# Self-attention stage: the odd bias terms of step 0's second tile made and summed on GpSimd

## What was changed

For step 0 alone, the terms of the second tile are split. Even terms stay as they were, now all through buffer 0. Odd terms are made by GpSimd itself with a `tensor_scalar`, and summed by GpSimd with a `tensor_tensor` into `odd_sum`, which lies in the room of step 1's sum. At the end one more DMA addition puts `odd_sum` into the sum. VectorE no longer makes the odd terms, and waits for that last addition before it begins step 1's sum, which is written over `odd_sum`. The chain of additions of step 0 has 17 members instead of 32.

```diff
-CHAINED_FIRST = HID
+CHAINED_FIRST = HID // 2 + 1
+MADE_FIRST = HID // 2
...
+        odd_sum = sums[:, 1, BY_DMA]
...
             def sa_terms():
+                pool.wait_ge(coef_set, 1)
+                pool.wait_ge(dist_ld, 16)
                 for n in range(HID):
...
-                    pool.wait_ge(made, n + 1)
-                    add(n, 0, relu[:, n % 2, BY_DMA])
+                    if n % 2 == 0:
+                        pool.wait_ge(made, n // 2 + 1)
+                        add(n // 2, 0, relu[:, 0, BY_DMA])
+                    else:
+                        to = odd_sum if n == 1 else relu[:, 1, BY_DMA]
+                        if n > 3:
+                            pool.wait_ge(odd_added, n // 2 - 1)
+                        nc.gpsimd.tensor_scalar(to, dist[:, 0, BY_DMA], knot[:, n:n + 1], slope[:, n:n + 1],
+                                                ALU.max, ALU.mult).then_inc(odd_made, 1)
+                        pool.wait_ge(odd_made, n // 2 + 1)
+                        if n > 1:
+                            nc.gpsimd.tensor_tensor(odd_sum, odd_sum, to, ALU.add).then_inc(odd_added, 1)
                     if b < B - 1 and i == 2 * SG - 1:
                         root(b, FT)
+                pool.wait_ge(odd_added, HID // 2 - 1)
+                add(HID // 2, 0, odd_sum)
...
             def sa_term(n):
-                if n >= 2:
+                if n % 2 == 0:
                     for i in range(2):
-                        dve.wait_ge(added[i], 16 * (n - 1))
-                make_term(n, n % 2, dist[:, 0])
+                        dve.wait_ge(added[i], 16 * (n // 2))
+                    make_term(n, 0, dist[:, 0])
...
                     if p == 0 and k == 0 and more:
                         dve.wait_ge(dist_ld, 16 * (s + 2))
+                        if s == 0:
+                            for i in range(2):
+                                dve.wait_ge(added[i], 16 * CHAINED_FIRST)
                         begin_sum(s + 1, slot)
```

More of the change, by code:

```diff
@@ L181, in build @@
         added = sems("added0", "added1")
+        (odd_made, odd_added) = sems("odd_made", "odd_added")
         (multiplied, product_copied, product_st) = sems("multiplied", "product_copied", "product_st")
@@ L334, in pair @@
                 elif p == 4 and s < STEPS - 2:
-                    sp.wait_ge(made, HID * (s + 1) + 1)
+                    sp.wait_ge(made, MADE_FIRST + s * HID + 1)
                     sp.wait_ge(relu_done, HID * (s + 1))
@@ L455, in pair @@
                         add(CHAINED_FIRST + s * CHAINED, (s + 1) % 2, maskb)
-                    pool.wait_ge(made, (s + 1) * HID + u + 1)
+                    pool.wait_ge(made, MADE_FIRST + s * HID + u + 1)
                     add(CHAINED_FIRST + s * CHAINED + u + 1, (s + 1) % 2, relu[:, u % 2, BY_DMA])
```

## What the kernel has to compute

```python
hbias = jax.nn.relu(dist[..., None] @ Wth + bth)      # 32 hidden units
qs_bias = (hbias @ Wto + bto)[..., 0]
logits = jnp.einsum('btnh,bfnh->bnft', k, q)
logits = logits + bias + qs_bias[:, None]
w = jax.nn.softmax(logits, axis=-1)
```

## Baseline

| what | value |
|---|---|
| time, median of 3 | 3778.02 us |
| profiled execution, time / span | 3781.75 us / 3780.0 us |
| TensorE (PE) busy | 3627.7 us (96%) |
| VectorE (DVE) busy | 3248.0 us (86%) |
| ScalarE (ACT) busy | 2829.1 us (75%) |
| GpSimd (POOL) busy | 982.6 us (26%) |
| stretch 100 to 200 us: DVE busy in each 20 us | 19.52, 15.78, 16.00, 18.35, 13.31 us |
| the same stretch: PE busy | 16.30, 16.27, 16.64, 18.67, 14.05 us |
| the same stretch: POOL busy | 6.24, 5.86, 4.68, 7.96, 5.59 us |

### Profiler output for the unedited kernel

The page is one execution under the profiler, slowest core; times in us unless marked ns, Lnnn a source line. Parts: engine busy times, 40 slices in busy tenths (PEclk is TensorE's granted clock), DMA queues, the critical chain, the costliest instruction groups (busy, mean ns, idle before and its releaser), DMA issues. The chain is left out here.

```text
span 3780.0 us, 80895 instructions
## 1 busy us (share of the span) xinstructions
PE 3627.7 (96%) x32332; PEld 3364.3 (89%) x32332; DVE 3248.0 (86%) x5418; ACT 2829.1 (75%) x4467; POOL 982.6 (26%) x1100
## 2 busy tenths in 40 slices
PE   5889999999999999999999999999999999999977
PEld 4779999999999999999999999999999999999954
DVE  6889889898898899988898899899898998995447
ACT  4667878778787878788787778788788878786521
POOL 1332222222222322322222223223222322220000
PEclk7789999999999999999999999999999999999979
DMA  7888878878787878878787778878787878772000
GB/s 185 167 164 170 152 146 164 154 150 165 151 160 151 160 147 162 154 152 162 150 163 155 151 154 154 156 154 159 155 159 157 154 159 152 138 147 41 10 28 17
DMA packets 236326, 541.67 MB, mean 143 GB/s; under 512 B 27952, under 2 KB 89904, under 8 KB 235952
## 3 DMA queue, kind: packets, MB, share of 16 engines
q0 software_dynamic: 151776, 432.06, 63.5%
q1 hardware_dynamic: 84176, 104.44, 9.2%
HBM read 99.15 MB, written 5.24 MB: 28 GB/s over the span
## 5 line engine op out<-in xcount | busy, mean ns | idle before, releaser
L430 POOL DMA_DIRECT2D sums<-relu x1024 | 906.8, 934 | 2366.8 <-DVE relu L956 1551.9
L839 ACT ACTIVATE probT<-banks 128x512 f32<-128x512 f32 (+1 forms) x2048 | 940.3, 516 | 632.6 <-PE banks L471 632.2
L636 PE MATMUL banks<-ctxT,qk_sb 128*128 128x400 f32 (+1 forms) x6144 | 1250.7, 352 | 4.7 <-DVE nmA L1150 3.8
L636 PEld LDWEIGHTS banks<-ctxT,qk_sb 128*128 128x128 f32 x6144 | 1091.2, 189 | 8.1 <-DVE nmA L1150 5.1
L471 PE MATMUL banks<-ident,prob 128*128 128x128 f32 (+1 forms) x6848 | 958.7, 279 | 21.3 <-ACT product L813 6.4
L951 DVE SCALAR_TENSOR_TENSOR sums<-relu,slope,sums 128x1601 f32<-128x1601 f32 x497 | 932.8, 1877 | 0.0
L1150 DVE CUSTOM_DVE_ANT_0 prob<-banks,sums 128x1200 f32<-128x1200 f32 x512 | 719.4, 1405 | 219.7 <-PE banks L636 132.6
L828 ACT ACTIVATE prob<-prob,nm 128x1601 f32<-128x1601 f32 x512 | 840.2, 1641 | 78.7 <-DVE nm L1150 76.1
L471 PEld LDWEIGHTS banks<-ident,prob 128*128 128x128 f32 (+1 forms) x6848 | 787.9, 142 | 120.7 <-issue 46.5
L785 ACT ACTIVATE relu<-dist,neg_knot 128x1601 f32<-128x1601 f32 x512 | 841.1, 1644 | 44.3 <-DVE sums L951 34.0
L671 PE MATMUL banks<-probT,value 128*64 128x128 f32 (+1 forms) x13312 | 784.0, 275 | 17.2 <-DVE xcur L1107 17.0
(11 more groups left out here) (149 smaller groups left out, 1946.2 us busy)
## 6 DMA issues: line engine op xcount, KB each, us to landing
sums<-relu POOLq DMA_DIRECT2D x512, 400.5 KB, 5.7
sums<-relu POOLq DMA_DIRECT2D x512, 400.0 KB, 4.2
dist<-in_fside SPq DMA_DIRECT2D x16, 1601.0 KB, 9.1
wpair<-products SPq DMA_DIRECT2D x128, 128.0 KB, 2.7
maskb<-in_mask SPq DMA_DIRECT2D x16, 800.5 KB, 5.9
ctxT_in<-in_ctxT SPq DMA_DIRECT2D x16, 800.5 KB, 5.9
wpair<-in_wv SPq DMA_DIRECT2D x128, 64.0 KB, 3.4
wo<-in_wo SPq DMA_DIRECT2D x256, 32.0 KB, 3.0
```

The costliest lines, as they stand in the source:

```text
L430: nc.gpsimd.dma_start(sums[:, parity, BY_DMA, lo:hi], buf[:, lo:hi], accum_op=ALU.add).then_inc(added[i], 16)
L636: last = mat(psum[:, 3 * c + i, 0:z - a], qk_sb[:, parity, qp, k % 2, (k // 2) * P:(k // 2 + 1) * P].bitcast(F32R), ctxT[:, s % 2, cp, a:z ...
L839: last = fun(probT[0:m, (u - 1) % 2, ts[0]:ts[-1] + 1, :], psum[0:m, 4 + g % 2, 0:len(ts) * P].rearrange("p (t q) -> p t q", q=P), ACT.Copy)
```

## Measured

Slower: a run takes 1.7% more time than it did.

The kernel with the change takes 3844.96 us (median of 4 runs, 3841.79 to 3846.67) against 3779.05 us before, measured on the same chips. The ratio is 1.0174, with a 95% interval of 1.0157 to 1.0192.

What follows compares the result with a forecast made beforehand. The prediction took VectorE to bound the self-attention stage, TensorE close behind and setting the time afterwards. It summed 22 us saved - 16 of meetings - 3 of last wait = 3 us gained, 3775 us, range 3762 to 3791.

Steps and rivals of the forecast that it cites:

- VectorE bounds the stage, and what the stage loses reaches the end nearly whole: Self-attention stage: VectorE is the bound, TensorE close behind; TensorE sets the time afterwards, so stage gains or losses nearly all remain.
- Saved on VectorE, 17 us of makings and most of 12.6 us of waits for a buffer: Self-attention stage: 16 makings at about 1.1 us and most DMA buffer waits leave VectorE, at most 29 us.
- About 7 us of that turned into waits for TensorE, 22 us left: Self-attention stage: about a quarter of the at most 29 us saved becomes longer VectorE waits for TensorE, leaving 22 us.
- VectorE and GpSimd shut each other out: Self-attention stage: a tiny GpSimd operation took 2.78 us instead of 1.26 meeting a VectorE addition; the reverse was expected too.
- The price of a meeting, 1 us for each odd term, 16 us in all: Self-attention stage: VectorE meets GpSimd once per odd term, about 1 us on average; GpSimd making 2 us, addition 3.5 us.
- The wait for the last addition, 3 us: Before step 1's sum: last DMA addition lands about 258 us, the sum would begin at 255.2, so 3 us lost.
- The way named for a slower kernel: Every wide GpSimd addition holds VectorE 2.5 us instead of 1: 40 us loss against 22, about 3795 us; slower by over 0.2%: 0.27.

Runs made afterwards that it cites:

- 800 columns: The change with GpSimd's odd makings (except the first) and all its additions on 800 of 1601 columns, rest left out: 3786.82 us, ratio 1.0019.

## Afterwards

### Why the prediction was wrong

The main cause of the measured outcome is that GpSimd's wide makings and additions kept VectorE's operations from SBUF to SBUF waiting while they ran, in a stage that VectorE bounds. They lengthened unchanged VectorE operations by 91.2 us in the stage, and with GpSimd's operations cut from 1601 to 8 columns, everything else kept, the 66 us lost became 10 us gained.

The prediction forecast 3775 us in a range of 3762 to 3791 us; the kernel took 3844.96 us. Point by point:

- **VectorE bounds the stage, and what the stage loses reaches the end nearly whole: right.** The beginning of step 1's sum on VectorE, which marks the end of the stage, moved by 65.2 us and the span by 64.8 us.
- **Saved on VectorE, 17 us of makings and most of 12.6 us of waits for a buffer: right.** VectorE made 16 terms fewer at 1.1 us, and the waits for a buffer are gone after.
- **About 7 us of that turned into waits for TensorE, 22 us left: too hopeful by some 8 us.** With GpSimd's operations on 8 columns the stage ended only 14.2 us earlier. In that run VectorE waited 45.7 us for TensorE up to the beginning of step 1's sum, against 35.8 before, which is 9.9 us more and not 7, and 3.9 us of the waits for a buffer stayed.
- **VectorE and GpSimd shut each other out: right in kind.** The prediction read it from a tiny GpSimd operation that a VectorE addition held up, and expected the reverse too, which the kernel after shows: four maskings that took 1.14 us before took 10.73 us beside a making and an addition of GpSimd.
- **The price of a meeting, 1 us for each odd term, 16 us in all: this is the step that failed.** It was 91.2 us over 16 odd terms, 5.7 us each. Two sizes went wrong. First, the prediction estimated a GpSimd making at 2 us from VectorE's 1.1 nearly doubled; it took 6.42 us, nearly six times as long. The addition at 3.5 us was right (3.58, with a mean of 3.7). GpSimd's wide operations fill 159.5 us of the stage (97.5 + 6.4 + 55.6), not some 85 us. Second, it counted one meeting a term with an average rest. Making and addition stand back to back with 0.08 us between them, and the four queries that VectorE masks in turn met both. The making was the dearer half: with GpSimd making the odd terms and the DMAs adding them the kernel lost 46.6 us (45.5 us of lengthening, and 16.6 us of longer waits for a buffer that the change doesn't have), with GpSimd only adding them it lost 11.5 us (13.1 us of lengthening). Both together lengthen VectorE by 32.6 us more than the two alone. The timeline suggests why: an addition alone mostly runs while VectorE reads TensorE's banks, as from 119.97 to 123.58 with the sum alone, where VectorE read them from 120.19 to 122.86; a making takes up that stretch, and the addition behind it falls on VectorE's work in SBUF. No run tried that order by itself.
- **The wait for the last addition, 3 us: too small.** It was 7.41 us. From the last even making (to 301.39) to the landing of the last DMA addition (320.40) it took 19.0 us instead of the 15 us predicted, as the making in between took 7.07 instead of 2 us. With makings of 4.35 us, at 800 columns, the wait was 2.6 us.

The sum with the measured terms: 91.2 lengthened - 17.8 makings - 12.6 of buffer waits within the stage + 7.4 last wait = 68.2 us, against 65.2 us measured at the beginning of step 1's sum. The difference of 3.0 us is covered by VectorE's waits for TensorE and for the norm, which are 3.5 us shorter in all (36.6 against 40.1 us). TensorE's granted clock was lower in the stage, a mean of 0.67 against 0.76 over 150 to 200 us, but it was back at 0.81 there when GpSimd's operations were narrow, and VectorE did not wait longer for TensorE than before: it came with the loss and was no cause of its own.

The way named for a slower kernel, an addition that holds VectorE for 2.5 us, was the right mechanism and less than half the size: 40 us, where 91.2 were measured. Its sum was also a little off: 3778 + 40 - 22 is 3796 us and not 3795, and 3799 with the 3 us of the last wait, all of it above the range, which ended at 3791. The rows read from the profile before had no wide GpSimd operation, so the making's 2 us were a guess, and the range did not carry the chance that it was three times that.

### What to carry to other kernels

Idle time of GpSimd is not free while VectorE is the bound: in this kernel each wide GpSimd operation on SBUF took most or all of its length out of the time in which VectorE could run its operations from SBUF to SBUF. Count how long GpSimd will be at work on SBUF, operation by operation, and lay that against the gaps between such VectorE operations, not against GpSimd's idle share. A trace gives this away by unchanged instructions that take longer without being idle; shrinking the suspected operations to a few columns, with all operations and waits kept, tells it from a cost of order in one run.

### What the runs showed of the hardware that was not expected

- GpSimd's `tensor_scalar` with two operations and two per-partition scalars (128x1601, fp32) took 6.42 us, more than its two-input `tensor_tensor` at 3.58 us. On 800 columns they took 3.77 and 2.00 us on average, on 8 columns mostly 1.05 and 0.20 us. Estimated from the widest and the narrowest: (6.42 - 1.05) / 1593 = 3.4 ns a column for the making and (3.58 - 0.20) / 1593 = 2.1 ns for the addition. VectorE's making of the same width is 1.11 us. The Trainium skill, page "GPSIMD Engine Reference", section "4.1 Engine selection", puts two-input work at about twice VectorE's time, which agrees (3.58 against 1.88 us), and one-input work at roughly line rate, which this making does not: the measurement decides.
- VectorE operations were let in at different moments. One that makes a term, with one SBUF input, was held to about the end of GpSimd's operation: the making that started at 143.20 ended at 147.60, 0.86 us after GpSimd's addition (to 146.74), and takes 1.11 us by itself. An addition with two SBUF inputs got in earlier, still while GpSimd's making was on record: it started at 139.74 and ended at 143.28, only 0.20 us after the making (136.66 to 143.08), though it takes 1.87 us by itself. Behind a GpSimd addition it was held nearly to the end: with the sum alone on GpSimd it ended at 233.39, 1.69 us after the addition (to 231.70). So it is something in the making that ends early; what was not tried. GpSimd's recorded ends are rough, so these differences are estimates.

The timeline of the kernel after, first VectorE, then GpSimd; the last two rows are those of the kernel with the sum alone on GpSimd:

```profile
139.74 3.54 DVE L970 SCALAR_TENSOR_TENSOR sums<-relu,slope,sums 128x1601 f32<-128x1601 f32 x1
143.20 4.40 DVE L975 TENSOR_SCALAR relu<-dist,knot,slope 128x1601 f32<-128x1601 f32 x1
...
136.66 6.42 POOL L452 TENSOR_SCALAR relu<-dist,knot,slope 128x1601 f32<-128x1601 f32 x1
143.16 3.58 POOL L456 TENSOR_TENSOR sums<-sums,relu 128x1601 f32<-128x1601 f32 x1
...
230.59 2.80 DVE L968 SCALAR_TENSOR_TENSOR sums<-relu,slope,sums 128x1601 f32<-128x1601 f32 x1
...
228.13 3.57 POOL L454 TENSOR_TENSOR sums<-sums,relu 128x1601 f32<-128x1601 f32 x1 [1.88 <-DVE relu L1064]
```
